# Scores and weighted sums with backward moving operands and strided stationary operands

### What does this kernel compute?

```python
h = jnp.maximum(_layernorm(x, axis=-1), 0.0)
query = jnp.einsum('bnd,od->bno', h, Wq_w) + Wq_b
keyt = jnp.einsum('bnd,od->bno', h, Wk_w) + Wk_b
value = jnp.einsum('bnd,od->bno', h, Wv_w) + Wv_b
weight = jnp.einsum('bqd,bkd->bqk', query, keyt)
weight = adj * jnp.exp(weight)
weight = weight / jnp.sum(weight, axis=2, keepdims=True)
return x + jnp.einsum('bqk,bkd->bqd', weight, value)
```

### What was edited?

Four helpers give strided views. In uT_hi and uT_lo the columns of two halves of a group of 512 keys are interleaved (a step of 8 bytes from one column of a stationary operand to the next); in pT_hi and pT_lo those of four query tiles (a step of 16 bytes). ScalarE and VectorE write, and VectorE reads back, with these steps. TensorE reads the stationary operands of scores and weighted sums with them, and takes the moving operand and the place in PSUM from the last column to the first.

```diff
+        def by_query_tile(t, u):
+            return t[:, u % RING].rearrange("k (q m) -> k m q", m=TPH)
+        def query_tiles(t, u):
+            return t[:, u % RING].rearrange("k (m q) -> k m q", m=TPH)
+        def by_key_tile(t, c, half):
+            return t[:, c, half * BANK:(half + 1) * BANK].rearrange("d (y t) -> d t y", t=2)
+        def key_tiles(bank):
+            return work[:, bank].rearrange("d (t y) -> d t y", t=2)
...
-                    act.activation(uT_hi[:, c, half * BANK:(half + 1) * BANK], work[:, U_BANK[g]], ACT.Identity,
+                    act.activation(by_key_tile(uT_hi, c, half), key_tiles(U_BANK[g]), ACT.Identity,
                                    bias=a_col[:, c:c + 1]).then_inc(uT_hi_ready, 1)
...
-                    act.activation(pT_hi[:, u % RING], prob[:, u % RING], ACT.Copy).then_inc(pT_hi_ready, 1)
+                    act.activation(by_query_tile(pT_hi, u), query_tiles(prob, u), ACT.Copy).then_inc(pT_hi_ready, 1)
...
-                    dve.scalar_tensor_tensor(out=uT_lo[:, c, cols], in0=work[:, U_BANK[g]],
-                                             scalar=a_col[:, c:c + 1], in1=uT_hi[:, c, cols].bitcast(F32),
+                    dve.scalar_tensor_tensor(out=by_key_tile(uT_lo, c, half), in0=key_tiles(U_BANK[g]),
+                                             scalar=a_col[:, c:c + 1], in1=by_key_tile(uT_hi, c, half).bitcast(F32),
                                              op0=ALU.add, op1=ALU.subtract).then_inc(uT_lo_ready, 1)
...
-                    dve.tensor_tensor(pT_lo[:, u % RING], prob[:, u % RING], pT_hi[:, u % RING].bitcast(F32),
-                                      ALU.subtract).then_inc(pT_lo_ready, 1)
+                    dve.tensor_tensor(by_query_tile(pT_lo, u), query_tiles(prob, u),
+                                      by_query_tile(pT_hi, u).bitcast(F32), ALU.subtract).then_inc(pT_lo_ready, 1)
...
+            def backwards(t):
+                return t[:, ::-1]
...
-                keys = slice(i * P, (i + 1) * P)
+                keys = slice(i % 2 * P, (i % 2 + 1) * P)
...
-                    last = product(work[:, u % 2], uT_hi[:, c, keys], uT_lo[:, c, keys],
-                                   hT_hi[:, c, queries], hT_lo[:, c, queries], c == 0, c == CH - 1)
+                    last = product(backwards(work[:, u % 2]), by_key_tile(uT_hi, c, i // TPH)[:, i % TPH // 2, keys],
+                                   by_key_tile(uT_lo, c, i // TPH)[:, i % TPH // 2, keys],
+                                   backwards(hT_hi[:, c, queries]), backwards(hT_lo[:, c, queries]),
+                                   c == 0, c == CH - 1)
...
-                    last = product(o_ps[:, m], pT_hi[:, u % RING, m * P:(m + 1) * P],
-                                   pT_lo[:, u % RING, m * P:(m + 1) * P],
-                                   v_hi[:, i], v_lo[:, i], i == 0, i == TILES - 1)
+                    last = product(backwards(o_ps[:, m]), by_query_tile(pT_hi, u)[:, m], by_query_tile(pT_lo, u)[:, m],
+                                   backwards(v_hi[:, i]), backwards(v_lo[:, i]), i == 0, i == TILES - 1)
```

More of the change, by code:

```diff
@@ L814, in graph @@
                     half, c = divmod(g, CH)
-                    cols = slice(half * BANK, (half + 1) * BANK)
-                    dve.scalar_tensor_tensor(out=uT_lo[:, c, cols], in0=work[:, U_BANK[g]],
-                                             scalar=a_col[:, c:c + 1], in1=uT_hi[:, c, cols].bitcast(F32),
+                    dve.scalar_tensor_tensor(out=by_key_tile(uT_lo, c, half), in0=key_tiles(U_BANK[g]),
+                                             scalar=a_col[:, c:c + 1], in1=by_key_tile(uT_hi, c, half).bitcast(F32),
                                              op0=ALU.add, op1=ALU.subtract).then_inc(uT_lo_ready, 1)
```

### What does the profiler show before the change?

The page is one execution under the profiler, slowest core; times in us unless marked ns, Lnnn a source line. Parts: engine busy times, 40 slices in busy tenths (PEclk is TensorE's granted clock), DMA queues, the critical chain, the costliest instruction groups (busy, mean ns, idle before and its releaser), DMA issues.

```text
span 2122.3 us, 29216 instructions
## 1 busy us (share of the span) xinstructions
PE 2116.4 (100%) x9323; PEld 1750.0 (82%) x9323; DVE 1624.2 (77%) x3692; ACT 783.0 (37%) x1408; POOL 621.6 (29%) x400
## 2 busy tenths in 40 slices
PE   9999999999999999999999999999999999999999
PEld 7888888888888888888888888888888888888887
DVE  5777787876878867888777877778877787777855
ACT  5252332524334243342433424234242332523321
POOL 2330424304243141421404224042240423304222
PEclk9999999999999999999999999999999999999999
DMA  5323323233323324133332333323333323233211
GB/s 164 80 80 80 93 77 70 79 94 85 87 52 86 93 81 98 40 99 79 98 80 51 108 59 99 80 59 99 77 82 80 79 80 79 79 80 96 63 40 60
DMA packets 211420, 172.07 MB, mean 81 GB/s; under 512 B 7417, under 2 KB 200193, under 8 KB 203265
## 3 DMA queue, kind: packets, MB, share of 16 engines
q1 hardware_dynamic: 211168, 171.08, 31.7%
q10 hardware_dynamic: 160, 0.14, 0.0%
HBM read 137.63 MB, written 33.55 MB: 81 GB/s over the span
## 4 chain that ended last, share of the span: by engine, by line
PE 100%; DVE 0%; ACT 0%; issue 0%; DVEq 0%; POOL 0%; POOLq 0%
PE work L922 22%; PE work L924 22%; PE work L923 22%; PE o_ps L922 11%; PE o_ps L924 11%; PE o_ps L923 11%; PE o_ps L1055 1%; PE work L965 0%; PE work L1069 0%; DVE res L798 0%; PE work L1062 0%; PE o_ps L1034 0%; DVE v_lo L745 0%; ACT v_hi L454 0%; DVEq L72 0%
## 5 line engine op out<-in xcount | busy, mean ns | idle before, releaser
L834 DVE TENSOR_TENSOR prob<-e_sb,prob 128x512 f32<-128x512 f32 x256 | 223.5, 873 | 270.4 <-ACT e_sb L517 268.5
L922 PE MATMUL work<-hT_hi,uT_hi 128*128 128x512 f32 x1024 | 398.3, 389 | 0.0
L923 PE MATMUL work<-hT_lo,uT_hi 128*128 128x512 f32 x1024 | 398.3, 389 | 0.0
L924 PE MATMUL work<-hT_hi,uT_lo 128*128 128x512 f32 x1024 | 398.3, 389 | 0.0
L922 PE MATMUL o_ps<-v_hi,pT_hi 128*128 128x512 f32 x1024 | 398.3, 389 | 0.0
L923 PE MATMUL o_ps<-v_lo,pT_hi 128*128 128x512 f32 x1024 | 398.3, 389 | 0.0
L924 PE MATMUL o_ps<-v_hi,pT_lo 128*128 128x512 f32 x1024 | 398.3, 389 | 0.0
L374 POOL TENSOR_TENSOR prob_sum<-prob 128x512 f32<-128x512 f32 x32 | 41.6, 1300 | 1042.7 <-DVE prob L834 1042.7
L374 POOL TENSOR_TENSOR prob_sum<-prob_sum,prob 128x512 f32<-128x512 f32 x192 | 263.0, 1370 | 225.2 <-DVE prob L834 225.2
L517 ACT ACTIVATE e_sb<-work,s_col 128x512 f32<-128x512 f32 x256 | 175.7, 686 | 392.6 <-PE work L924 392.1
L767 DVE STREAM_TRANSPOSE prob<-adj_in 128x512 f32<-128x512 f32 x256 | 280.7, 1096 | 0.0
(11 more groups left out here) (102 smaller groups left out, 3017.5 us busy)
## 6 DMA issues: line engine op xcount, KB each, us to landing
adj_in<-in_adj_dram SPq DMA_DIRECT2D x256, 256.0 KB, 4.6
xn<-in_x_dram SPq DMA_DIRECT2D x128, 256.0 KB, 5.5
res<-in_x_dram SPq DMA_DIRECT2D x32, 1024.0 KB, 4.8
out_dram<-res SPq DMA_DIRECT2D x31, 1024.0 KB, 3.9
adj_in<-in_L_gnn_Wk_w_dram SPq DMA_DIRECT2D x4, 256.0 KB, 4.4
adj_in<-in_L_gnn_Wq_w_dram SPq DMA_DIRECT2D x4, 256.0 KB, 4.7
res<-in_L_gnn_Wv_w_dram SPq DMA_DIRECT2D x2, 512.0 KB, 7.4
out_dram<-res SPq DMA_DIRECT2D x3, 256.0 KB, 2.7
```

The lines of the kernel that those rows point to most:

```text
L834: dve.tensor_tensor(prob[:, u % RING], e_sb[:, u % 2], prob[:, u % RING], ALU.mult).then_inc(prob_ready, 1)
L922: pe.matmul(out_ps, lhs_hi, rhs_hi, start=first, stop=False)
L923: pe.matmul(out_ps, lhs_hi, rhs_lo, start=False, stop=False)
L924: return pe.matmul(out_ps, lhs_lo, rhs_hi, start=False, stop=last)
```

### How fast was the old version?

| | |
|---|---|
| median time of two runs | 2124.47 us |
| time of the profiled execution | 2124.05 us |
| its span, first to last instruction | 2122.3 us |
| granted TensorE clock, mean | 1.000 |
| TensorE matmul, share of the span | 100% |
| TensorE weight load | 82% |
| VectorE | 77% |
| ScalarE | 37% |
| GpSimd | 29% |
| chain that ended last, share of TensorE | 100% |

### Faster or slower?

Run time went up by 1.9%.

The kernel after the change takes 2165.68 us (median of two runs, 2165.62 to 2165.75) where the kernel before takes 2124.47 us: the ratio is 1.0193, with a 95% interval of 1.0168 to 1.0217. It is 41.2 us slower. The profiled execution took 2165.75 us, its span is 2163.9 us, and the granted clock is 0.999.

The account below looks back on a forecast made before the run. The prediction took TensorE to bound the kernel. With no instruction, column or byte removed, load growth hidden and slower ScalarE and VectorE mostly covered, the sum on the path was about zero: 2120 us, range 2040 to 2190.

Parts of the forecast that it names:

- Only TensorE's steps count: Whole kernel: TensorE bounds it, busy in 100% of the span with its clock granted in full; 6144 matmuls are changed.
- A moving operand taken backwards keeps its neighbours: Scores and weighted sums: columns taken backwards stay neighbours, so the same 512 columns per step were expected.
- 512 columns plus 13 ns: Step between matmul starts, 0.227 us: 213 ns of column stream and some 13 ns between two streams.
- The order of the writes into PSUM costs nothing: Scores and weighted sums: places in PSUM taken backwards stay neighbours, so the same 512 columns per step were expected.
- A strided weight load fits under the step: Loads reading every second or fourth float: about 0.13 us apart, under the 0.227 us step, so their growth is hidden.
- four strided loads in 0.57 us: Transposes of weight wv, loading in steps of four floats: (0.57 - 0.19) / 3 = 0.13 us apart, taken as evidence.
- ScalarE and VectorE get slower, but not on the path: Writes with gaps: VectorE up to 1735 of 2122 us, most covered by four buffers; sum on the path about zero.
- the 111 us allowed for: VectorE's 256 subtractions of L841, were each half as long again: 256 x 0.87 / 2 = 111 us gained.
- The way to a faster time: Rival: new order removes the 13 ns from SBUF reads meeting, 82 us, 2042 us; faster by over 2% had chance 0.36.
- The strongest way to a slower time: Rival: strided or backward reads meet more often, adding 82 us, 2206 us; slower by over 2% had chance 0.25.
- The chances: Whole kernel's time: faster by over 2% 0.36, within 2% 0.39, slower by over 2% 0.25.

### Why was the prediction wrong?

The prediction said no change, 2120 us, between 2040 and 2190 us. Measured were 2165.68 us: inside the range, but 41.2 us slower where no change was forecast. What it held, step by step:

- *Only TensorE's steps count.* Right. TensorE is busy in 100% of the span before and after, and it waits 2.6 us in all.
- *A moving operand taken backwards keeps its neighbours, so the step from one matmul's start to the next stays at 512 columns plus 13 ns.* Wrong, and this step alone is enough for the miss. With the moving operand read backwards and nothing else changed the kernel took 2165.60 us; the step went from 0.2267 to 0.2333 us, and 6144 x 0.0067 us is 41 us.
- *The order of the writes into PSUM costs nothing.* Right: with that alone turned round the kernel took 2124.64 us against 2124.41 us.
- *A strided weight load fits under the step, so its growth is hidden.* Wrong as well, though the kernel after doesn't show it. With the strided layout kept and every operand read forward, the kernel took 2171.07 us. Its loads in steps of 16 bytes lasted 310 ns, more than a step, and the step grew to 0.2350 us. Its loads in steps of 8 bytes lasted 193 ns, well below a step, and the step still grew from 0.2267 to 0.2333 us. A load that ends in time wasn't free: in this kernel the step of the matmul beside it grew. The evidence that the prediction took, four strided loads in 0.57 us at the start, was of transposes of 128 columns and could say how fast loads follow each other, not what they do to a stream of 512. The same trace had a nearer row, which the prediction passed over: the product of the two weights at the start loads in steps of 16 bytes too, for matmuls of 512 columns, and these loads took 315 ns.
- *ScalarE and VectorE get slower, but not on the path.* Right, with VectorE's part sized too small. Its subtraction went from 871 to 1241 ns, 256 x 0.370 = 95 us, of the 111 us allowed for; VectorE as a whole gained 141 us and was busy for 1765 us, not 1735. ScalarE's rounding of prob went from 633 to 1210 ns. No wait of TensorE came of it.
- *The way to a faster time: the new order takes the 13 ns between two streams away, 82 us.* Nothing of the kind came: no changed group of matmuls on 512 columns had a step below 0.2267 us in any run. The 13 ns stood also where the values were cut to 384 columns: a step of 173.3 ns is 160 ns of columns at 2.4 GHz and 13 ns more.
- *The strongest way to a slower time: strided or backward reads add another 13 ns, 82 us.* The direction was right, the size was twice the measured one, 6.7 ns.
- *The chances.* "Within 2%" was held likeliest, and the measured ratio of 1.0193 lies just inside it, but by luck: it was meant for steps that stay the same, and all 6144 got longer. The interval, 1.0168 to 1.0217, reaches over the line.

The main cause of the measured 41.2 us is that every changed matmul takes 16 cycles longer between starts, and the read of the moving operand from the last column to the first is sufficient for all of it (2165.60 us alone). The strided weight loads are sufficient as well (2171.07 us alone). Neither is necessary: with the backward order taken away from the kernel after it took 2171.07 us, with the strides taken away 2165.92 us. In the kernel after the steps are those of the kernel with the backward order alone, 0.2333 us in scores and weighted sums alike although their weight loads last 197 and 312 ns; with strides and forward order the weighted sums took 0.2350 us. So once the stream goes backwards, the strides of the load add nothing that these runs can show. Why they don't add is open. That loads and stream meet in SBUF, the memory in which the kernel keeps both operands, fits the strides, but it is argued, not shown: with every stationary operand of scores and weighted sums replaced by one column read 128 times, such meetings should have become fewer, and instead the forward steps of scores rose from 0.2267 to 0.2317 us on average.

The Trainium skill, "Advanced Engine Details and Errata", section "SBUF Cachelines", says that SBUF has lines of 16 bytes and that an access pattern needs at least two hits on a line to run at full rate. In the kernel after the durations agree: loads of two floats of a line in turn (steps of 8 bytes) took 197 ns against 188, loads of one float of each line (steps of 16 bytes) 312 ns; ScalarE's writes in these steps took 722 against 690 ns and 1210 against 633 ns. By that rule a backward read of the moving operand, four hits to a line, would be free, and with that change alone the time would be that of the kernel before; here the measurement decides. With groups of four floats read each from its last to its first the step of the u products was 0.2272 us on average, against 0.2268 us in the kernel before; with such groups taken from the last to the first the step of the weighted sums was 0.2333 us. By that rule loads in steps of 8 bytes would be free too, and with the strides alone the step of the scores, which have such loads, grew to 0.2333 us. Nor is the stride all that sets how long a load lasts. In the kernel before, loads in steps of 16 bytes took 315 ns for the weight products at the start, with 512 moving columns, and 210 ns for the transposes, with 128:

```profile
L1055 PEld LDWEIGHTS o_ps<-adj_in 128*128 128x128 f32 x32 | 9.4, 315 | 3.3 <-issue 1.4
...
L1062 PEld LDWEIGHTS work<-ident,res 128*128 128x128 f32 x16 | 2.2, 210 | 0.4 <-issue 0.2
```

### What carries over to other kernels?

Where matmuls follow each other without a gap, judge a new access pattern by the distance from one start to the next over a dozen matmuls, not by the duration of a weight load or by whether it ends in time: 7 ns on each of 6144 matmuls were 41 us here. Unless a run shows otherwise, keep the moving operand ascending and the stationary operand contiguous, as either change alone cost 2% here; if an order must be turned round, turn it on the PSUM side, which was free here. When a change has two halves, run each alone: here the loss of the whole was the loss of either half, and undoing only one would have gained nothing.

### What did the runs show of the hardware that was not expected?

- Reading the moving operand backwards cost 16 cycles (6.7 ns) per 512 columns of float32r, and less on 384 columns (4.2 ns). The order of groups of four floats cost (0.2333 us a step), the order inside them next to nothing (0.2272 us on average, against 0.2268).
- Strided weight loads lengthened the step of the matmuls beside them even where they ended well within it (193 ns long, step 0.2333 instead of 0.2267 us).
- Backward reads (41.5 us) and strided weight loads (46.7 us) together cost 41.2 us.
- A stationary operand that is one column read 128 times kept the load at 189 ns, yet the forward matmuls beside it took a step of 0.2317 us on average instead of 0.2267 us:

```profile
L931 PEld LDWEIGHTS work<-hT_lo,uT_hi 128*128 128x128 f32 x1024 | 193.4, 189 | 43.2
```
